# Query and key products in three parts, tokens in frame order up to the values, and 128-token tiles behind attention

**Profile.** How to read it: one execution, slowest core, us unless ns; L and a number is a source line. 1 busy time by engine, 2 the same in 40 slices (tenths; PEclk the granted TensorE clock), 3 DMA queues, 4 the chain that set the end, 5 groups by cost and what they waited for, 6 DMA issues and landing times.

```text
span 528.4 us, 11947 instructions
## 1 busy us (share of the span) xinstructions
PE 507.7 (96%) x4229; PEld 488.7 (92%) x4229; DVE 318.9 (60%) x735; ACT 273.3 (52%) x439; POOL 276.8 (52%) x350
## 2 busy tenths in 40 slices
PE   8889999999999999999999999889999799999997
PEld 7789999999999999999999999789898599999996
DVE  3667777777777777777784455856357865122222
ACT  1466666666666666666674466653245542012111
POOL 2565757575757575757533379755412300145434
PEclk9999999999999999999999999999999999999999
DMA  6400000000000000000007100001500030600001
GB/s 149 125 1 1 2 2 0 0 0 0 0 0 0 0 0 0 0 0 0 0 1 281 79 2 2 0 2 38 187 2 2 2 91 3 239 0 1 1 0 45
DMA packets 8063, 16.63 MB, mean 31 GB/s; under 512 B 1456, under 2 KB 6879, under 8 KB 7264
## 3 DMA queue, kind: packets, MB, share of 16 engines
q1 hardware_dynamic: 8032, 16.21, 9.5%
HBM read 14.41 MB, written 1.79 MB: 31 GB/s over the span
## 4 chain that ended last, share of the span: by engine, by line
PE 80%; ACT 6%; DVE 5%; issue 5%; POOL 2%; DMA 0%; POOLq 0%; ACTq 0%; DVEq 0%; SPq 0%
PE ps L682 26%; PE ps L1017 6%; PE ps L733 6%; PE ps L690 4%; PE ps L692 4%; PE ps L691 4%; PE ps L664 4%; ACT early L1076 3%; PE ps L996 2%; PE ps L1000 2%; PE ps L997 2%; PE ps L999 2%; PE ps L998 2%; PE ps L626 2%; PE ps L656 2%
## 5 line engine op out<-in xcount | busy, mean ns | idle before, releaser
L1060 ACT ACTIVATE sq<-ps 128x512 f32<-128x512 f32 (+3 forms) x107 | 60.1, 561 | 114.9 <-PE ps L692 81.6
L1232 POOL TENSOR_TENSOR rstd<-vare,neg_half 128x4 f32<-128x4 f32 (+3 forms) x107 | 103.8, 970 | 9.7 <-POOL vare L1229 2.6
L682 PE MATMUL ps<-shared,x 128*128 128x128 f32 (+1 forms) x696 | 104.5, 298 | 0.4 <-ACT x L1067 0.4
L682 PEld LDWEIGHTS ps<-shared,x 128*128 128x128 f32 x696 | 93.6, 191 | 4.0 <-ACT x L1067 0.6
L682 PE MATMUL ps<-shared,early 128*128 128x128 f32 x672 | 89.5, 275 | 1.5 <-ACT early L1076 0.8
L1229 POOL TENSOR_TENSOR vare<-var,eps 128x4 f32<-128x4 f32 (+3 forms) x107 | 27.5, 257 | 117.1 <-DVE var L1377 117.1
L1377 DVE TENSOR_REDUCE var<-sq 128x4 f32<-128x512 f32 (+3 forms) x107 | 67.7, 633 | 34.3 <-ACT sq L1060 34.1
L682 PEld LDWEIGHTS ps<-shared,early 128*128 128x128 f32 x672 | 82.9, 192 | 2.2 <-ACT early L1067 0.9
L1224 POOL TENSOR_TENSOR rstd<-vare,neg_half 128x10 f32<-128x10 f32 x40 | 78.1, 1955 | 7.8 <-DVE vare L1350 6.5
L1384 DVE TENSOR_TENSOR yn<-ps,rstd 128x512 f32<-128x512 f32 (+3 forms) x107 | 68.3, 638 | 9.4 <-POOL rstd L1232 9.1
L1067 ACT ACTIVATE x<-ps,col 128x512 f32<-128x512 f32 (+3 forms) x96 | 71.3, 743 | 4.1 <-PE ps L733 4.1
(11 more groups left out here) (215 smaller groups left out, 958.7 us busy)
## 6 DMA issues: line engine op xcount, KB each, us to landing
x<-gate_table SPq DMA_DIRECT2D x1, 3072.0 KB, 9.7
shared<-in_down SPq DMA_DIRECT2D x1, 1728.0 KB, 8.4
wg_a<-in_gate SPq DMA_DIRECT2D x1, 1152.0 KB, 5.0
wg_b<-in_gate SPq DMA_DIRECT2D x1, 1152.0 KB, 7.5
wu_a<-in_up SPq DMA_DIRECT2D x1, 1152.0 KB, 9.5
wu_b<-in_up SPq DMA_DIRECT2D x1, 1152.0 KB, 11.7
shared<-in_x SPq DMA_DIRECT2D x2, 450.0 KB, 7.5
shared<-in_conv_w SPq DMA_DIRECT2D x1, 640.0 KB, 9.4
```

Of the source, the lines that this page charges most:

```text
L682: return nc.tensor.matmul(prod[g.bank][:, P * t:P * (t + wide)], src[:, P * frame:P * frame + P], cw[:, base + block:base + block + wide, ...
L1232: pool.tensor_tensor(rstd[:, g.par, 0:t], vare[:, g.par, 0:t], neg_half[:, 0:t], ALU.pow).then_inc(rstd_done, 1)
```

**Old kernel.**

| what | us |
|---|---|
| median of 3 runs | 536.1 (531.38, 536.1, 536.29) |
| the profiled execution, its own time | 530.52 |
| its span in the trace | 528.4 |
| TensorE busy | 507.7 (96%) |
| VectorE / ScalarE / GpSimd busy | 318.9 / 273.3 / 276.8 |
| granted TensorE clock, all 40 slices of the span | 9 tenths or more |

**Computes.**

```python
for w, g, b, s in zip(conv_ws, ln_gs, ln_bs, strides):      # 7 convolutions, 128 channels
    h = gelu(layernorm(conv1d(h, w, s), g, b))
h = layernorm(h, fln_g, fln_b) @ proj_w + proj_b            # 12 tokens of 192 a clip
h = h + attention(layernorm(h))      # 12 heads of 16; q, k, v, softmax within a clip, output product
y = layernorm(h)
# router: softmax over 8 experts, top 2; each expert and a shared network: silu(y Wg) * (y Wu) @ Wd
h = h + alpha * shared(y) + (1 - alpha) * sum_e gate_e(y) * expert_e(y)
```

**Modification.** Columns of yT go from clip order to frame order (half, frame, pair of clips, tile), so that the columns of frames 0 to 3 and those of frames 4 and 5 can be multiplied apart. q and k are cut into three parts of 128 columns: frames 0 to 3 of the first four tiles (EARLY, multiplied once the first batch is copied, three groups before and three after the turn of the last frame), frames 4 and 5 of all tiles (LATE, multiplied when everything is there), and frames 0 to 3 of the last four tiles (between the attention steps). 30 dummy products (`keep_clock`) ahead of the last turn are gone: 15 calls, two records each. ScalarE makes the copies of the early and the interleaved groups, in the first four steps before the exponential and the turned scores. Scores, values and v read every eighth column. Behind the values tokens are in clip order; the output product, the residual and the LayerNorm work on six tiles of 128 tokens in `acc` itself, and the trip of h2 through HBM (`moved`) is gone. The first half is turned at the head of the last attention step, ahead of the last tile's turn, and split before it is copied; the sixth output product stands behind the first hidden unit. GpSimd computes the first half's rstd before the scaling of tile 6, not of tile 7.

```diff
-QKV_FIRST = 6
-QKV_REST = (3, 3, 2, 2)
-REST = [("q", 0, 1, 4), ("q", 1, 1, 5), ("q", 2, 1, 6), ("v", 0, 0, 7), ("v", 1, 0, 4), ("k", 0, 1, 5),
-        ("k", 1, 1, 7), ("k", 2, 1, 6), ("v", 0, 1, 7), ("v", 1, 1, 4)]
+EARLY, LATE = 0, 2
+QKV = ([("qk"[k // 3], k % 3, EARLY, (4, 7)[k % 2]) for k in range(6)]
+       + [("qk"[k // 3], k % 3, LATE, (5, 6, 4, 7, 5, 6)[k]) for k in range(6)])
+QKV_EARLY, QKV_FIRST = 6, 12
+QKV_REST = (2, 3, 3, 2)
+QKV += [("v", 0, 0, 7), ("v", 1, 0, 4), ("v", 0, 1, 5), ("v", 1, 1, 6), ("q", 0, 1, 7),
+        ("q", 1, 1, 6), ("q", 2, 1, 7), ("k", 0, 1, 6), ("k", 1, 1, 6), ("k", 2, 1, 7)]
+REST_FREE = (0, 0, 0, 0, 1, 4, 5, 6, 8, 7)
+OUT_STEP = {4: 0, 5: 1, 6: 2, 8: 3, 9: 4, 10: 5}
...
+        def of_part(cols, t):
+            if t == LATE:
+                return cols.rearrange("p (g k) -> p g k", k=HALF)[:, :, HALF - P:]
+            v = cols.rearrange("p (g k a) -> p g k a", k=KT, a=NT)
+            return v[:, :, 0:P // PAIRS_T, NT // 2 * t:NT // 2 * (t + 1)]
+        def of_tile(cols, a):
+            return cols.rearrange("p (k a) -> p k a", a=NT)[:, :, a]
...
 # SyncE
-            sp.wait_ge(h2_ready, NT)
-            sp.dma_start(moved.rearrange("(a p) e -> p a e", p=TT), h2).then_inc(h2_moved, 16)
-            sp.wait_ge(h2_moved, 16)
-            sp.dma_start(acc, moved.rearrange("(f p) e -> p f e", p=FT)).then_inc(h2_moved, 16)
-            sp.wait_ge(h2_moved, 32)
+            sp.wait_ge(h2_ready, NF)
...
 # TensorE
             turn_tokens1(1)
-            keep_clock(15, 7)
-            turn_tokens1(2)
...
             pe.wait_ge(att_in, ATT_LOADS * 16)
+            pe.wait_ge(yTa_ready, 1)
+            pe.wait_ge(yTb_ready, 1)
+            for g in range(3):
+                wait(pe, early_copied, g - 1)
+                qkv(g)
+            turn_tokens1(2)
+            for g in range(3, QKV_EARLY):
+                pe.wait_ge(early_copied, g - 1)
+                qkv(g)
             pe.wait_ge(yTa_ready, len(BATCHES))
             pe.wait_ge(yTb_ready, len(BATCHES))
-            for g in range(QKV_FIRST):
+            for g in range(QKV_EARLY, QKV_FIRST):
...
                 qkv(g)
...
-                        last = nc.tensor.matmul(ps[0:TT, r, KT * c:KT * c + KT], qT[rows, c, TT * a:TT * a + TT],
-                                                kT[rows, c, KT * a:KT * a + KT], start=False, stop=True, skip_group_check=True)
+                        last = nc.tensor.matmul(ps[0:TT, r, KT * c:KT * c + KT], of_tile(qT[rows, c, :], a),
+                                                of_tile(kT[rows, c, :], a), start=False, stop=True, skip_group_check=True)
...
-            for step_a in range(NT + 3):
+            for step_a in range(NT + 2):
                 if step_a < NT:
                     scores(step_a)
-                if 0 <= step_a - 2 < NT:
-                    turn_scores(step_a - 2)
-                if step_a >= 3:
-                    output(step_a - 3)
                 if step_a < len(QKV_REST):
...
                         qkv(QKV_FIRST + k)
+                if step_a == NT + 1:
+                    pe.wait_ge(shifted, NT)
+                    turn_tokens(0, 2, 3)
+                if 0 <= step_a - 2 < NT:
+                    turn_scores(step_a - 2)
+                if step_a in OUT_STEP:
+                    output(OUT_STEP[step_a])
                 if 0 <= step_a - 2 < NT:
                     values(step_a - 2)
-                if step_a == LN2_STEP + 1:
-                    pe.wait_ge(shifted, NT)
-                    turn_tokens(0, 0, 1)
...
-            pe.wait_ge(att_copied, NT)
-            for v in range(EARLY_UNITS - 1):
-                hidden_units(v)
-                router_tile(v)
+            hidden_units(0)
+            output(NF - 1)
+            pe.wait_ge(yTa_ready, len(BATCHES) + 1)
+            pe.wait_ge(yTb_ready, len(BATCHES) + 1)
+            hidden_units(1)
+            router_tile(0)
+            router_tile(1)
+            hidden_units(2)
+            router_tile(2)
             turn_tokens(1, 4, 5)
...
 # ScalarE
+            copy_frames(0)
+            nc.scalar.activation(table_warm[:, :], neg_half[:, 0:1], ACT.Exp)
+            copy_frames(1)
+            copy_group(0, early_copied)
+            copy_group(1, early_copied)
+            act.wait_ge(att_in, ATT_LOADS * 16)
+            nc.scalar.activation(pairs_sb[:, :], pairs_raw[:, :], ACT.Copy).then_inc(pairs_ready, 1)
+            copy_group(2, early_copied)
+            copy_frames(2)
+            for g in range(3, QKV_EARLY):
+                copy_group(g, early_copied)
...
             for step_a in range(NT + 2):
-                a = step_a - 2
-                if 0 <= a < NT:
-                    act.wait_ge(att_turned, a + 1)
...
                 if step_a < len(QKV_REST):
                     first = sum(QKV_REST[:step_a])
                     for k in range(first, first + QKV_REST[step_a]):
...
                         copy_group(QKV_FIRST + k, rest_copied)
...
+                    exponential(step_a)
+                    if step_a >= 2:
+                        copy_turned(step_a - 2)
+                else:
+                    if step_a == NT + 1:
+                        high_tokens(0, 2)
+                    copy_turned(step_a - 2)
+                    if step_a < NT:
+                        exponential(step_a)
+                if step_a >= 2:
+                    copy_values(step_a - 2)
+            copy_tokens(0, 2)
...
 # VectorE
+                if step_a == NT + 1:
+                    low_tokens(0, 2)
+                if step_a in OUT_STEP:
+                    add_output(OUT_STEP[step_a])
+                if step_a == NT - 1:
+                    norm_tokens(0, (0,))
+                if step_a == NT:
+                    norm_tokens(0, (1, 2))
+                if step_a == NT + 1:
+                    copy_tokens(0, 2)
```

More of the change, by code:

```diff
@@ L385, in audio_tower @@
                 5: early[:, TILES[4] * P:(TILES[4] + TILES[5]) * P], 6: x6}
-        stat, mv = sb("stat", [P, NT, 6]), sb("mv", [P, NT, 2])
-        vtok, rtok = sb("vtok", [P, NT]), sb("rtok", [P, NT])
+        stat, mv = sb("stat", [P, NF, 6]), sb("mv", [P, NF, 2])
+        vtok, rtok = sb("vtok", [P, NF]), sb("rtok", [P, NF])
         own = HEADS * TT
-        h1, h2 = (x3[0:TT, own + k * NT * E:own + (k + 1) * NT * E].rearrange("p (a e) -> p a e", e=E) for k in range(2))
+        h1 = x3[:, own:own + NF * E].rearrange("p (f e) -> p f e", e=E)
         h1_frames = x3[:, own + NT * E:own + NT * E + NF * E].rearrange("p (f e) -> p f e", e=E)
         y1 = x3[:, own + 2 * NT * E:own + 2 * NT * E + NF * E].rearrange("p (f e) -> p f e", e=E)
-        y = x3[0:TT, own + 2 * NT * E:own + 2 * NT * E + NT * 2 * P].rearrange("p (a e) -> p a e", e=2 * P)
+        y = x3[:, own + 2 * NT * E:own + 2 * NT * E + NF * 2 * P].rearrange("p (f e) -> p f e", e=2 * P)
         acc = early[:, 0:NF * E].rearrange("p (f e) -> p f e", e=E)
@@ L470, in audio_tower @@
             sem(n) for n in ("ln_stats", "ln_norm", "ln_turned", "yTa_ready", "yTb_ready"))
-        qkv_done, qk_by_act, qk_by_dve, rest_copied = (
-            sem(n) for n in ("qkv_done", "qk_by_act", "qk_by_dve", "rest_copied"))
+        qkv_done, early_copied, qk_by_act, qk_by_dve, rest_copied = (
+            sem(n) for n in ("qkv_done", "early_copied", "qk_by_act", "qk_by_dve", "rest_copied"))
         scores_done, top_done, shifted, exp_done = (sem(n) for n in ("scores_done", "top_done", "shifted", "exp_done"))
@@ L506, in wait, with own_cols, as_part @@
                 eng.wait_ge(s, value)
[L508 to L512, removed]
+        def own_cols(cols, par):
+            return cols.rearrange("p (q par h f) -> p par q h f", q=PAIRS_T, par=2, f=NF)[:, par]
+        def of_part(cols, t):
[3 more added lines that the diff above has]
+            return v[:, :, 0:P // PAIRS_T, NT // 2 * t:NT // 2 * (t + 1)]
+        def as_part(cols, t):
+            if t == LATE:
+                return cols.rearrange("p (g k) -> p g k", k=P)
+            return cols.rearrange("p (g k a) -> p g k a", k=P // PAIRS_T, a=NT // 2)
+        def of_tile(cols, a):
+            return cols.rearrange("p (k a) -> p k a", a=NT)[:, :, a]
         def qkv_copy(g, copy):
-            what, c, t, b = qkv_group(g)
+            what, c, t, b = QKV[g]
             if what == "q":
-                return copy(qT[:, c, HALF * t:HALF * t + HALF], ps[:, b, 0:HALF])
+                return copy(of_part(qT[:, c, :], t), as_part(ps[:, b, 0:2 * P], t))
             if what == "k":
-                return copy(kT[:, c, HALF // 2 * t:HALF // 2 * (t + 1)], ps[:, b, 0:HALF // 2])
+                return copy(of_part(kT[:, c, :], t), as_part(ps[:, b, 0:P], t))
             for odd in range(2):
@@ L546, in turned_tokens, with by_pair, in_rows @@
             return ps[:, a, 0:P], ps[0:E - P, b, 0:P]
[L548 to L552, removed]
-            return last
+        def by_pair(k, copy, buf, turned):
```

(150 more changed lines are left out.)

59 lines of the change are left out of this document (12 added, 47 removed).

**Predicted.** Behind the last conv group the kernel was taken as a chain of short stages where only moving TensorE's work earlier counts. Gains of 0.5 + 1.0 + 1.5 = 3 us (0.6%) gave 533 us, range 526.5 to 538.

**Outcome.** Run time went up by 0.84%.

| | before | after |
|---|---|---|
| median, us | 531.61 (529.09 to 536.77, 20 runs) | 536.29 (534.07 to 541.83, 20 runs) |
| ratio | | 1.0084 (95%: 1.0053 to 1.0114) |
| profiled execution, us | 530.52 | 536.16 |
| its span, us | 528.4 | 534.4 |

The kernel got slower by 0.84%, about 4.5 us.

What follows compares the result with a forecast made beforehand.

Steps and rivals of the forecast that it cites:

- Scores start 0.5 us earlier: Ahead of attention: with q and k groups cut to 128 columns, the first scores come at about 382 us, a gain of 0.5 us.
- The first four steps gain 2.6 us and give back 1.6 to waits on ScalarE: First attention steps, filled by TensorE: smaller groups save 2.6 us; TensorE's waits as ScalarE copies first give back 1.6 us.
- 1.5 us leaves the chain behind attention: Between attention and hidden layer: half the tokens turned, copied and split before the last values, taking about 1.5 us off.
- The rest of the hidden layer keeps its order: Hidden layer after its start: order unchanged, no term in the sum; the removed h2 round trip was off the chain.
- The strongest way to the other side: Attention's eight steps: strided operands or copy stalls cost 1.0 us each, 8 us less the 3, giving 541 us; no own chance.
- within 1%: Whole kernel: outcome class for a time within 1% of the kernel before, chance 0.60.

**Why the prediction was wrong.**

The main cause: q, which the score products load as weights, lies eight columns apart after the change, and a load of 96 such columns took 272 ns instead of 160. That stretched the score products of each of the eight attention steps from 0.65 to 1.24 us, 4.7 us of TensorE's work in all. With q alone stored in a row the ratio to the kernel before fell from 1.0084 to 1.0009, some 4.0 us (3.5 us by the executions whose mean clock was 0.989 or more, 535.1 and 531.6 us); with q alone put eight apart in the kernel before, attention up to the hidden layer took 3.0 us more.

The prediction added up gains of 0.5, 1.0, 1.5 and 0 us. From the turn of frame 4 on, the traces show +0.6 us up to the first scores, -2.5 in the first four attention steps, -2.1 in the rest of attention and -1.0 behind it, 5.0 us lost; the medians lie 4.7 us apart. Step by step:

- *Scores start 0.5 us earlier.* Right: from the turn of frame 4 to the first scores 13.40 us became 12.78. Products that stream four columns at a time out of every eight run at full pace: a record of 128 such columns starts every 0.11 us, as a turn of 128 columns in a row does.
- *The first four steps gain 2.6 us and give back 1.6 to waits on ScalarE.* This is the step that failed. They got 2.5 us longer. The sum kept the score and value products at their old length: it put the cost of the strided operands at nothing and left it to the rival. Strided scores cost 4 x 0.59 = 2.4 us here and strided values 2 x 0.36 = 0.7 us. The waits for the turned scores were sized about rightly, 2 x 0.97 = 1.9 us for 1.6. Together, 2.4 + 0.7 + 1.9 - 2.6 = 2.4 us of the 2.5. Two terms outside this sum nearly cancel: the two v groups took 0.6 us longer, and an output product of 0.7 us moved out of the stretch. With q and k stored in a row and all else kept, this stretch took 20.0 us against 19.7 before; with the values in a row too, 19.3.
- *1.5 us leaves the chain behind attention.* The split did move off the chain, as forecast, but the hidden layer started later: the rest of attention grew by 2.1 us. From the fifth step's scores to the eighth's 8.79 us became 10.81. The prediction took the softmax chain as the limit of these steps, 2.65 to 3.16 us each. With 0.59 us more for scores and 0.36 for values TensorE itself became the limit, at 3.60 us and hardly any idle time. From there to the hidden layer, where the split is, 11.03 us became 11.12, with the clock at its lower level for 3.4 us of it. Where the clock held in this part, it took 10.03 us, with the strides kept (the exponential put first in the first four steps) as with q and k stored in a row: 1.0 of the 1.5 us is there. With q and k in a row the rest of attention as a whole shrank, by 0.8 us.
- *The rest of the hidden layer keeps its order.* The change itself moved the sixth output product behind the first hidden unit, and this part lost 1.0 us: TensorE was busy 0.8 us longer and idle 0.2 us longer. The output product takes 0.5 us there, and a router product waits 0.42 us for a copy behind the second split, where before one waited 0.34 us (timeline of TensorE after the change):

```profile
429.20 0.49 PE L942 MATMUL ps<-wo_sb,x 128*128 128x192 f32 x2
429.53 0.49 PE L943 MATMUL ps<-wo_sb,x 65*128 65x192 f32 x2
...
437.64 0.39 PE L1052 MATMUL ps<-wr_a,early 128*128 128x9 f32 x2 [0.42 <-ACT early L1190]
```

 Where the other 0.4 us goes these lines don't show. The loss, 0.9 us, remains when q and k lie in a row. There the four stretches (up to the scores, the first four steps, the rest of attention, the hidden layer to the end) differ from before by -0.5, +0.3, -0.8 and +0.9 us and add up to nothing: 530.58 against 530.88 us, where 3 us of gain were forecast.
- *The strongest way to the other side* was named rightly, strided operands at 1.0 us a step; measured were 0.59 + 0.36 = 0.95 us. The prediction had no rows for it. The 5 us that it gave as the loss, 8 less the gain of 3, are near the measured 4.7, in part by luck: no gain of 3 us was there to take off. The 0.84% falls under "within 1%", which had the chance of 0.60, but on the other side of the forecast. The prediction also started from 536.1 us, the median of three runs; over 20 runs the kernel before took 531.61 us, so 533 us, meant as a gain of 3 us, lay above the kernel before.

The Trainium skill, page "SBUF — State Buffer", section "Door 1: The DMA port swizzle", says that SBUF has lines of 16 bytes and that an access pays when it goes to a new line, with at least two hits in a line needed for full pace. These traces agree for the load: with columns eight apart, 32 bytes, it took 272 ns for 160. They agree for the streamed operand of the early q and k products too, which lies in fours, 16 bytes, and cost nothing (0.11 us a record). The page also gives four f32 elements as the distance that is free; here loads at that distance took 268 ns, so the measurement decides that it is not.

The clock is a second, smaller term. After the change it was at 0.50, the level of 1.2 GHz, from 419.6 to 423.0 us; TensorE had been busy 0.86 of the 1.6 us before. There six turns took 1.22 us for 0.72. Against the run with the exponential first, whose clock held, the fall cost 1.1 us between the eighth step's scores and the hidden layer (after the change, then that run):

```profile
416.24:427.36 11.12, 8.95 (x132) 7.46 (x132) 7.57 (x22) 4.48 (x12) 3.31 (x4) 0.85 0.01 2
417.27:427.30 10.03, 7.88 (x132) 6.52 (x133) 7.59 (x22) 4.50 (x12) 3.32 (x4) 1.00 0.01 2
```

Ahead of the scores the clock stayed at 1.00 without the 30 dummy products. The fall doesn't carry the result: executions with a mean clock of 0.989 or more have a median of 535.1 us after the change and of 530.1 to 530.2 us before it, on two other occasions. With the values in a row as well as q and k, the mean clock was below that in six of ten executions; with q and k alone in none. Why it falls in one execution and not in another these runs don't settle, nor whether dummy products in the gaps of the last steps would hold it; that was not tried.

**What to carry to other kernels.**

A layout that lets one product start earlier is paid by every product that reads it: before interleaving, count the readers, and the weight loads among them first. Let the copy out of PSUM do the scattering when its engine has time to spare; here ScalarE was busy 1.5 us longer ahead of the scores, the scores came 0.2 us later for it, and all but 0.4 us of the loss was taken back. And when a gain is forecast on one engine's chain, add the new lengths of the other engine's work first: a step that the softmax bounds at 3.1 us has only 0.4 us of room above TensorE's 2.65.

**What the runs showed of the hardware.**

- An f32 weight load of 96 columns on 32 rows: 160 ns in a row, 268 ns four columns apart, 272 ns eight apart. One of 48 columns on 128 rows (the keys of the v products): 122 ns in a row, 179 ns eight apart, while those products grew only from 246 to 255 ns; a group of 64 of them took 3.0 us for 2.7.
- The streamed operand's distance cost little in one place and much in another, and no run here shows why: k eight apart lengthened a step's 24 score records from 0.65 to 0.70 us. For the values, with loads of 32 columns (110 ns in the kernel before), the strided stream took 24 records from 0.53 to 0.89 us, and scattering in PSUM instead brought 0.53 us back.
- Longer products can hide their price in a median: the kernel before had a mean clock below 0.989 in 9 of 19 executions on one chip (536.2 us, against 530.1 us for the others), the one with strided q in none of ten, and the ratio came out at 1.0011.
